# A graph network layer: who copies the gathered row, and who adds the adaptation

## The chip, the cores and the metric

The kernel runs on one core of a Trainium2 chip. The metric is the device time of one execution in microseconds (us). The core has five engines with queues of their own: TensorE (PE, with its weight loads shown as PEld), VectorE (DVE), ScalarE (ACT), GpSimd (POOL) and SyncE (SP). Each works through its instructions in the order in which they were written, and they wait for one another by semaphores.

## The reference

Four message-passing layers follow each other over the same 206,250 edges and 6,250 nodes, with 48 features. The change is in the first:

```
gate = silu(edge_attr @ W1.T + b1) @ W2.T + b2          # 48 values per edge
ei = emb[atom_z[src]]; ej = emb[atom_z[dst]]            # 32 values per edge
adapt_logit = sum(ei * (ej @ adaptW.T), axis=-1)        # one value per edge
gate = gate + adapt_logit
cw = where(distances < 6, 0.5 * (cos(pi * distances / 6) + 1), 0)
msg = gate * h[dst] * (cw * node_mult[dst])
agg = segment_sum(msg, src);  tot = segment_sum(node_mult[dst], src)
x = h + agg / clip(tot, 1e-8)                           # then a layer norm
```

## The kernel before, in words

`layer0` computes this layer in one software pipeline. It has two parts that run side by side.

- The *chunk* part takes 101 chunks (`NC`) of 2,048 edges in their input order. TensorE and ScalarE compute the gate (`hidden`, `gated`; L2004, L1928, L2012), VectorE multiplies it by the cutoff (`evacuate`, L2104) and GpSimd scatters the finished records to slots in memory, 16 indirect transfers a chunk (L2250).
- The *main* part takes the slots back. There are 98 half tiles (`NH`), each of 5 units (`Q0`), and a unit is 5 columns (`U0`) of 128 slots. For each unit VectorE builds three selection matrices (`build`: `oT_d` L2147, `oT_s` L2152, `oh` L2160). TensorE gathers, from a table split in three bf16 parts, the 81 values of the destination node (`hm`, L2043: 48 features, the multiplicity, 32 values of `ej @ adaptW.T`) and the 32 values `ei` of the source node (L2073). VectorE forms `product` (L2167), its sum `reduced` (L2173) and `adapted` (L2177). ScalarE adds that one value per edge to the 48 gates (`gate`, L1941, five instructions a unit). VectorE multiplies (`message`, L2129) and splits the result in three bf16 parts (`rest_of` L2133, `low_part` L2137). TensorE sums it by source node (`spread`, L2024) and VectorE adds that to the total (`add`, L2194).

The loop `over_ticks` sets the order. In one *tick* every engine does one chunk and one half tile that is 11 ticks older (`MAIN`), so that ticks 11 to 100 hold both, and the last eight ticks hold a half tile alone. Twenty ticks at the head are written out, and after them the loop body is four ticks. Inside a tick the step `k` runs from 0 to 4, one unit each. TensorE has its chunk work in steps 0 (`hidden`), 1 (`gated`, `hidden`) and 2 (`gated`, and the transposes L2061); VectorE scales the gates in steps 2 and 4.

`q` is the number of a unit. In step `q` before the change:

- TensorE gathers `hm(q)` into one of two PSUM buffers. It first waits for `msg_ready` of unit q-2, since `message` reads 49 of the 81 values in that buffer. Then it does its chunk work, `spread(q-3)` and `ei(q)`.
- ScalarE copies the last 32 values of `hm(q)` to `fj` (L1954), does its chunk work, and then `gate(q-1)`.
- VectorE does `build(q)`, `message(q-2)`, `product(q-1)`, `rest_of(q-2)`, `reduced(q-1)`, `low_part(q-2)`, `adapted(q-1)` and `add(q-4)`.

SyncE sends out `oT_s` and `oh` for later layers and loads the slots of a half tile (L1891), after a wait for `t_ready`, the semaphore of the gates.

Of the kernel before, what the change touches and what calls it, by code (L numbers as in the profile page):

```python
# [27 lines left out]
ALU = mybir.AluOpType  # L28
# [3 lines left out]
P = 128  # L32
# [1742 lines left out]
def layer0(nc, ctx, m, ins, dram):  # L1775
# [19 lines left out]
    three = [take(U0, 3, PART) for _ in range(Q0)]  # L1795
    msg, rest, low = ([a[:, :, i, 0:H + 1] for a in three] for i in range(3))
    parts = [high_halves(a) for a in three]
    fj, prod = [take(U0, G) for _ in range(Q0)], [take(U0, G) for _ in range(2)]
    adapt, adaptc = [take(U0) for _ in range(Q0)], [take(U0) for _ in range(Q0)]
    table = [take(3, TW + 1, dt=bf16) for _ in range(2)]  # L1800
    own = [take(3 * G, dt=bf16) for _ in range(2)]
# [25 lines left out]
    od_ready, os_ready, oh_ready, hm_ready, fj_ready, ei_ready = (  # L1827
        sem("od"), sem("os"), sem("oh"), sem("hm"), sem("fj"), sem("ei"))
# [12 lines left out]
    with nc.Block() as block:  # L1841
# [77 lines left out]
        def _(act):  # L1919
# [13 lines left out]
                    act.wait_ge(scattered[i], b * (16 * T))  # L1933
                nc.scalar.copy(edge[i][:, :, H:SLOTREC], narrow[i]).then_inc(filled, 1)

            def gate(q, o, k):
                act.wait_ge(adaptc_ready, q + 1)
                if not before(q, Q0):
                    act.wait_ge(msg_ready, q - (Q0 - 1))
                for e in range(U0):  # L1940
                    last = nc.scalar.activation(t[k][:, e, 0:H], rec[o][:, k * U0 + e, 0:H], ACT.Identity,  # L1941
                                                bias=adaptc[k][:, e:e + 1])
                last.then_inc(t_ready, 1)

            def step(n, u, s):
                main, chunk, turned = within(n, MAIN, NH + MAIN), within(n, 0, NC), within(n, ROWS, NH + ROWS)
                for k in range(Q0):
                    if main:
                        h, o, _, _ = late(n, u, s, MAIN)
                        q = h * Q0 + k  # L1950
                        act.wait_ge(hm_ready, q + 1)
                        if not before(q, Q0):
                            act.wait_ge(prod_ready, q - (Q0 - 1))
                        nc.scalar.copy(fj[k], hm[(o + k) % 2][:, :, H + 1:TW]).then_inc(fj_ready, 1)  # L1954
                    if chunk and k < 2:
                        hidden(n, k)
                    if chunk and k == 3:
                        fill(n, u * 2 + s // 2, s % 2)
                    if turned and k == 0:
                        hr, orow, wr, _ = late(n, u, s, ROWS)  # L1960
                        act.wait_ge(rec_in[orow], wr * 16 + 16)
                        if not before(hr, 4):
                            act.wait_ge(fields_out, (hr - 3) * 16)
                            act.wait_ge(msg_ready, (hr - 3) * Q0)
                        nc.scalar.copy(short[orow].rearrange("p (f c) -> p f c", c=HC),
                                       rec[orow][:, :, H:H + 4].rearrange("p c f -> p f c")).then_inc(short_ready, 1)
                    if turned and k == 1:
                        hr, orow, wr, _ = late(n, u, s, ROWS)
                        nc.scalar.copy(fields[orow], rec[orow][:, :, H:SLOTREC].rearrange("p c f -> p f c")).then_inc(fields_ready, 1)
                    if turned and k == 2:  # L1970
                        hr, orow, wr, _ = late(n, u, s, ROWS)
                        if not before(hr, 2):
                            act.wait_ge(rows_out, (hr - 1) * 16)
                        act.wait_ge(row_mm, hr + 1)
                        nc.scalar.copy(rowbuf[orow % 2][0:HC, :], row_ps).then_inc(row_copied, 1)
                    if within(n, BROADCAST, NH + BROADCAST) and s % 2 == BROADCAST % 2 and k == 4:
                        ht, ot, _, b = late(n, u, s, BROADCAST)
                        if before(ht, 1):
                            act.wait_ge(tables_done, 1)
                        if not before(ht, 4):  # L1980
                            act.wait_ge(hm_ready, (ht - 2) * Q0)
                            act.wait_ge(ei_ready, (ht - 2) * Q0)
                        nc.scalar.copy(table[ot // 2][:, :, 0:TW], m.t0[:, col(b), :, 0:TW].rearrange("p j a f -> p (j a) f")).then_inc(table_ready, 1)
                        nc.scalar.copy(own[ot // 2], m.emb3[:, col(b), :].rearrange("p j f -> p (j f)")).then_inc(table_ready, 1)
                    if main and not before(q, 1):
                        gate(q - 1, o if k else (o + 3) % 4, (k + 4) % Q0)
                if before(n, 2) and n == 1:
                    square_root(nc, act, m, var_ready, std_ready, 1)
            over_ticks(act, END, step)
            gate(LAST - 1, (NH - 1) % 4, 4)  # L1990

        @block.tensor
        def _(pe):
            pe.wait_ge(weights_in, 16 * 8)
# [33 lines left out]
            def step(n, u, s):  # L2028
# [6 lines left out]
                for k in range(Q0):  # L2035
                    if main:
                        q = h * Q0 + k
                        pe.wait_ge(od_ready, q + 1)
                        if not before(q, 2):
                            pe.wait_ge(msg_ready, q - 1)  # L2040
                        for e in range(U0):
                            for a in range(3):
                                last = nc.tensor.matmul(hm[(o + k) % 2][:, e, :], oT_d[k][:, e * P:(e + 1) * P],  # L2043
                                                        table[o // 2][:, a, 0:TW], start=(a == 0), stop=(a == 2))
                        last.then_inc(hm_ready, 1)
# [15 lines left out]
                            last = nc.tensor.transpose(row_ps[:, f * P:(f + 1) * P], short[orow][:, f * HC:(f + 1) * HC], m.ident_h[:, :])  # L2061
                        last.then_inc(row_mm, 1)
                    if main:
                        if not before(q, 3):
                            spread(q - 3, o if k >= 3 else (o + 3) % 4, (k + 2) % Q0)
                        pe.wait_ge(os_ready, q + 1)
                        if not before(q, 1):
                            pe.wait_ge(prod_ready, q)
# [8 lines left out]
            for q in range(LAST - 3, LAST):  # L2077
                spread(q, (NH - 1) % 4, q % Q0)

        @block.vector  # L2080
        def _(dve):
# [43 lines left out]
            def message(q, o, k):  # L2125
                dve.wait_ge(t_ready, q + 1)
                if not before(q, Q0):
                    dve.wait_ge(summed, q - (Q0 - 1))
                nc.vector.tensor_tensor(msg[k], hm[(o + k) % 2][:, :, 0:H + 1], t[k], ALU.mult).then_inc(msg_ready, 1)  # L2129

            def rest_of(q, k):
                dve.wait_ge(msg_ready, q + 1)
# [6 lines left out]
            def build(h, o, k, w, b):  # L2139
# [11 lines left out]
                    dve.sem_inc(m.dve_turns, 1)  # L2151
                nc.vector.tensor_scalar(oT_s[k], row_s[o % 2][:, part], m.node[:, 0:1], None, ALU.is_equal).then_inc(os_ready, 1)  # L2152
                if k == 0:
                    dve.wait_ge(short_ready, h + 1)
                    dve.wait_ge(fields_ready, h + 1)
                if not before(q, 2 * Q0):
# [6 lines left out]

            def product(q, k, i):
                dve.wait_ge(ei_ready, q + 1)
                dve.wait_ge(fj_ready, q + 1)
# [29 lines left out]
            def step(n, u, s):  # L2196
# [10 lines left out]
                for k in range(Q0):  # L2207
                    q = h * Q0 + k
                    build(h, o, k, w, b)
                    if not before(q, 2):  # L2210
                        message(q - 2, o if k >= 2 else o1, (k + 3) % Q0)
                    if not before(q, 1):
                        product(q - 1, (k + 4) % Q0, (o + k + 1) % 2)
                    if not before(q, 2):
                        rest_of(q - 2, (k + 3) % Q0)
                    if not before(q, 1):
                        reduced(q - 1, (k + 4) % Q0, (o + k + 1) % 2)
                    if not before(q, 2):
                        low_part(q - 2, (k + 3) % Q0)
# [8 lines left out]
            message(LAST - 2, o, 3)  # L2228
            product(LAST - 1, 4, (LAST - 1) % 2)
            rest_of(LAST - 2, 3)  # L2230
            reduced(LAST - 1, 4, (LAST - 1) % 2)
            low_part(LAST - 2, 3)
            adapted(LAST - 1, o, 4)
            add(LAST - 4, o, 1, b)
            message(LAST - 1, o, 4)
            rest_of(LAST - 1, 4)
            low_part(LAST - 1, 4)
            for k in range(2, Q0):
                add(LAST - Q0 + k, o, k, b)
            dve.wait_ge(added, LAST)  # L2240

# [785 lines left out]
```

## Time and profile before

| | us |
|---|---|
| median of 3 runs | 7620.07 |
| lowest and highest | 7604.93, 7625.35 |
| profiled execution | 7610.7 |
| its span, first to last instruction | 7608.9 |

| engine | busy us | share of the span |
|---|---|---|
| PE | 4704.9 | 62% |
| PEld | 4096.4 | 54% |
| DVE | 4993.7 | 66% |
| ACT | 1171.9 | 15% |
| POOL | 4384.2 | 58% |

The share of a whole span mixes stages with different limits. The stage of the first layer lies between about 308 and 3005 us, and only the rows of that stretch tell what a change in it is worth. A row of the timeline gives the start, the duration, the engine, the source line and the operation, and in brackets how long the engine had been idle and what ended the wait ("issue" means nothing that the profile shows). PEclk is the granted clock of TensorE as a share of 2.4 GHz; its levels are 0.5 and 1.0.

### The profile page before, as it was taken

Reading aid. Unit: us, or ns where it says so; the run is one execution under the profiler, and the core shown is the slowest. Engines: PE = TensorE matmul, PEld = TensorE weight load, DVE = VectorE, ACT = ScalarE, POOL = GpSimd, SP = SyncE. Lnnn points to the kernel's source line nnn. Section 1 sums busy time; section 2 is a strip of 40 time slices with the busy share of each in tenths; the row PEclk is TensorE's granted clock in tenths of the full one; section 3 lists DMA queues with packets and bytes.
Section 4 is the critical chain, followed back from the end, with each engine's and each line's share of the span. In section 5 each row is a group of like instructions: output and inputs, shape, how many; then the busy total and the mean of one; then the engine's idle time right before and its main releaser. Section 6 shows DMA issues by size and latency. Waiting matters only on the chain. (4 is left out here: it accounts for less than half of the span.)

```text
span 7608.9 us, 173252 instructions
## 1 busy us (share of the span) xinstructions
PE 4704.9 (62%) x56892; PEld 4096.4 (54%) x56895; DVE 4993.7 (66%) x13635; ACT 1171.9 (15%) x4073; POOL 4384.2 (58%) x5548
## 2 busy tenths in 40 slices
PE   0247666666666665777777779455555555557775
PEld 0125555555555554666666665454545545546665
DVE  9726666666666668899999992344444444449997
ACT  0014333333433333000000002000000000000000
POOL 5276666666666561355555550677777777764443
PEclk9995555555655555799999995555555555557777
DMA  9236566556655664233333321111111111113332
GB/s 403 80 104 206 190 193 195 190 191 196 197 191 189 192 194 160 102 119 119 119 119 119 118 86 63 24 20 20 20 20 20 20 20 20 20 47 124 122 123 84
DMA packets 450899, 901.39 MB, mean 118 GB/s; under 512 B 122550, under 2 KB 358102, under 8 KB 443766
## 3 DMA queue, kind: packets, MB, share of 16 engines
q1 hardware_dynamic: 337880, 734.51, 28.9%
q0 software_dynamic: 104992, 87.86, 5.7%
q10 hardware_dynamic: 7422, 71.72, 2.3%
q8 instruction: 285, 4.67, 0.3%
q14 instruction: 320, 2.62, 0.1%
HBM read 584.30 MB, written 309.44 MB: 117 GB/s over the span
## 5 line engine op out<-in xcount | busy, mean ns | idle before, releaser
L2250 POOL DMA_INDIRECT slots<-q_work x1616 | 1628.5, 1008 | 1110.1 <-DVE q_work L2104 608.2
L1148 POOL DMA_INDIRECT q_work<-table,q_row x1616 | 1534.4, 950 | 709.8 <-issue 492.2
L1225 PE MATMUL q_sum_ps<-q_work 128*128 128x48 f32 x4768 | 1051.5, 414 | 990.1 <-DVE q_acc L1169 990.1
L1225 PEld LDWEIGHTS q_sum_ps<-q_work 128*128 128x128 f32 x4768 | 1028.3, 332 | 1013.2 <-DVE q_work L1186 982.0
L2043 PE MATMUL z_hm_ps<-q_work 128*128 128x81 bf16 x7350 | 545.9, 257 | 812.0 <-DVE q_work L2129 798.2
L2043 PEld LDWEIGHTS z_hm_ps<-q_work 128*128 128x128 bf16 x7350 | 469.3, 133 | 852.1 <-issue 651.0
L2543 POOL TENSOR_TENSOR q_work<-q_work 128x144 f32<-128x144 f32 (+1 forms) x882 | 410.0, 465 | 885.2 <-DVE q_work L2496 885.2
L2455 PE MATMUL y_got_ps<-q_work 128*128 128x144 bf16 x9800 | 814.4, 236 | 157.5 <-DVE q_work L2487 151.3
L2455 PEld LDWEIGHTS y_got_ps<-q_work 128*128 128x128 bf16 x9800 | 665.6, 103 | 185.6 <-DVE q_work L2487 179.5
L2129 DVE TENSOR_TENSOR q_work<-z_hm_ps,q_work 128x245 f32<-128x245 f32 x490 | 202.1, 412 | 813.3 <-ACT q_work L1941 813.0
L1186 DVE TENSOR_SCALAR q_work<-q_iota,q_local,q_now 128x128 f32<-128x128 f32 x2384 | 654.0, 360 | 85.3 <-PE q_sum_ps L1225 58.0
L1941 ACT ACTIVATE q_work<-q_work 128x48 f32<-128x48 f32 x2450 | 604.6, 324 | 1.7 <-DVE q_work L2177 1.7
L2480 DVE TENSOR_SCALAR q_work<-q_work,q_number 128x1152 bf16<-128x1152 f16 (+1 forms) x1176 | 594.4, 564 | 9.6 <-DMA q_work<-slot_fields 6.4
L2896 POOL TENSOR_TENSOR q_work<-q_work 128x240 f32<-128x240 f32 x490 | 333.8, 681 | 434.5 <-DVE q_work L2857 434.5
L2423 PE MATMUL y_sums<-q_work 128*128 128x48 bf16 x7203 | 436.8, 201 | 182.1 <-POOL q_work L2549 180.8
L1178 DVE TENSOR_SCALAR q_local<-q_work,q_base 128x16 f32 (+1 forms) x149 | 41.8, 280 | 761.4 <-issue 728.3
L2423 PEld LDWEIGHTS y_sums<-q_work 128*128 128x128 bf16 x7203 | 368.5, 129 | 274.9 <-POOL q_work L2549 225.8
L2024 PEld LDWEIGHTS z_sum_ps<-q_work 128*128 128x128 bf16 x7350 | 377.5, 124 | 233.8 <-issue 184.0
L2487 DVE TENSOR_REDUCE q_work<-y_got_ps 128x144 f32<-128x432 f32 (+1 forms) x882 | 497.2, 564 | 0.8 <-PE y_got_ps L2455 0.5
L2849 DVE TENSOR_TENSOR q_work<-q_spread,q_work 128x640 bf16<-128x640 f16 x490 | 439.0, 896 | 5.6 <-ACT q_work L2789 5.6
L2807 PE MATMUL x_sums<-q_work 128*128 128x144 bf16 x2450 | 316.6, 274 | 186.5 <-DVE q_work L2862 172.7
L2012 PE MATMUL z_gate_ps<-z_w,q_work 113*128 113x96 f32 x1616 | 350.4, 387 | 117.0 <-ACT q_work L1928 117.0
(261 smaller groups left out, 7400.8 us busy)
## 6 DMA issues: line engine op xcount, KB each, us to landing
q_work<-slot_rows SPq DMA_DIRECT2D x294, 800.0 KB, 4.2
src_rows<-q_work SPq DMA_DIRECT2D x490, 160.0 KB
src_cols<-q_work SPq DMA_DIRECT2D x490, 160.0 KB
q_work<-src_cols SPq DMA_DIRECT2D x98, 800.0 KB, 4.4
q_work<-src_rows SPq DMA_DIRECT2D x98, 800.0 KB, 4.4
slots<-q_work ACTq DMA_DIRECT2D x50, 1400.0 KB, 36.1
q_work<-slots SPq DMA_DIRECT2D x98, 700.0 KB
q_work<-in_attr_q SPq DMA_DIRECT2D x202, 160.0 KB
```

The costliest lines, as they stand in the source:

```text
L1148: nc.gpsimd.indirect_dma_start(out=got[s][:, t, :], out_offset=None, in_=table, in_offset=bass.IndirectOffsetOnAxis(ap=row[s][:, t:t + 1], ...
L1186: last = nc.vector.tensor_scalar(onehot[:, t, :], m.iota[:, :], local[:, t:t + 1], now[:, s % 2, t:t + 1], ALU.is_equal, ALU.mult)
L1225: mm = nc.tensor.matmul(sum_ps[:, :], onehot[:, t, :], got[s][:, t, :], start=(t == 0), stop=(t == T - 1))
L1941: last = nc.scalar.activation(t[k][:, e, 0:H], rec[o][:, k * U0 + e, 0:H], ACT.Identity, bias=adaptc[k][:, e:e + 1])
L2043: last = nc.tensor.matmul(hm[(o + k) % 2][:, e, :], oT_d[k][:, e * P:(e + 1) * P], table[o // 2][:, a, 0:TW], start=(a == 0), stop=(a == 2))
L2250: nc.gpsimd.indirect_dma_start(out=dram.slots, out_offset=bass.IndirectOffsetOnAxis(ap=place[s][:, t:t + 1], axis=0), in_=edge[s % 2][:, t ...
L2423: last = nc.tensor.matmul(sums[:, c // 10, (c % 10) * H:(c % 10 + 1) * H], oh[o][:, (first + e) // U0, :, (first + e) % U0], parts[k][:, e ...
L2455: last = nc.tensor.matmul(got_ps[:, k % 3, e * 3 * H:(e + 1) * 3 * H], oT[cell][:, r, at:at + P], table[o // 2][:, r, :], start=(r == 0), ...
L2480: last = nc.vector.tensor_scalar(oT[cell][:, r, 0:size * P], rows[o][:, at * P:(at + size) * P], m.number[:, r:r + 1], None, ALU.is_equal)
L2487: nc.vector.reduce_sum(got[k][:, 0:size, :], got_ps[:, k % 3, 0:size * 3 * H].rearrange("p (t a f) -> p t f a", a=3, f=H), AX.X).then_inc( ...
L2543: nc.gpsimd.tensor_tensor(rest[k][:, 0:size, :], msg[k][:, 0:size, :], parts[k][:, 0:size, 0, :], ALU.subtract).then_inc(rest_ready, 1)
L2849: nc.vector.tensor_tensor(oh[k], m.spread[:, :, :], local[o][:, k * U0:(k + 1) * U0].unsqueeze(1).to_broadcast([P, P, U0]), ALU.is_equal). ...
```

## The change

ScalarE now copies all 81 values of `hm(q)` out of PSUM into a buffer `taken[k]`, one instruction of 128 x 405 values a unit, and signals `hm_taken`. TensorE waits for `hm_taken` of unit q-2 where it waited for `msg_ready`. The five additions of ScalarE are gone; VectorE adds the adaptation to all five columns of a unit in one instruction `gate` on 128 x 240 values, and `message` reads `taken` instead of PSUM. `gate(q-2)` stands where `message(q-2)` stood, and `message`, `rest_of` and `low_part` come one unit later, as do `spread` and `add`. VectorE also waits once a half tile for the slots themselves (`rec_in`).

```
-    fj, prod = [take(U0, G) for _ in range(Q0)], [take(U0, G) for _ in range(2)]
+    taken, prod = [take(U0, TW) for _ in range(Q0)], [take(U0, G) for _ in range(2)]
+    hj, fj = [a[:, :, 0:H + 1] for a in taken], [a[:, :, H + 1:TW] for a in taken]
...
@@ ScalarE
-            def gate(q, o, k):
-                act.wait_ge(adaptc_ready, q + 1)
-                if not before(q, Q0):
-                    act.wait_ge(msg_ready, q - (Q0 - 1))
-                for e in range(U0):
-                    last = nc.scalar.activation(t[k][:, e, 0:H], rec[o][:, k * U0 + e, 0:H], ACT.Identity,
-                                                bias=adaptc[k][:, e:e + 1])
-                last.then_inc(t_ready, 1)
...
                         act.wait_ge(hm_ready, q + 1)
                         if not before(q, Q0):
-                            act.wait_ge(prod_ready, q - (Q0 - 1))
-                        nc.scalar.copy(fj[k], hm[(o + k) % 2][:, :, H + 1:TW]).then_inc(fj_ready, 1)
+                            act.wait_ge(msg_ready, q - (Q0 - 1))
+                        nc.scalar.copy(taken[k], hm[(o + k) % 2]).then_inc(hm_taken, 1)
...
-                    if main and not before(q, 1):
-                        gate(q - 1, o if k else (o + 3) % 4, (k + 4) % Q0)
...
@@ TensorE
                         if not before(q, 2):
-                            pe.wait_ge(msg_ready, q - 1)
+                            pe.wait_ge(hm_taken, q - 1)
...
-                        if not before(q, 3):
-                            spread(q - 3, o if k >= 3 else (o + 3) % 4, (k + 2) % Q0)
+                        if not before(q, 4):
+                            spread(q - 4, o if k >= 4 else (o + 3) % 4, (k + 1) % Q0)
...
@@ VectorE
+            def gate(q, o, k):
+                dve.wait_ge(adaptc_ready, q + 1)
+                nc.vector.tensor_tensor(t[k][:, :, 0:H], rec[o][:, k * U0:(k + 1) * U0, 0:H],
+                                        adaptc[k].unsqueeze(2).to_broadcast([P, U0, H]), ALU.add).then_inc(t_ready, 1)
...
-                nc.vector.tensor_tensor(msg[k], hm[(o + k) % 2][:, :, 0:H + 1], t[k], ALU.mult).then_inc(msg_ready, 1)
+                nc.vector.tensor_tensor(msg[k], hj[k], t[k], ALU.mult).then_inc(msg_ready, 1)
...
                 if k == 0:
+                    dve.wait_ge(rec_in[o], w * 16 + 16)
...
                     build(h, o, k, w, b)
                     if not before(q, 2):
-                        message(q - 2, o if k >= 2 else o1, (k + 3) % Q0)
+                        gate(q - 2, o if k >= 2 else o1, (k + 3) % Q0)
+                    if not before(q, 3):
+                        message(q - 3, (k + 2) % Q0)
...
-                    if not before(q, 4):
-                        add(q - 4, o if k >= 4 else o1, (k + 1) % Q0, b if k >= 4 else b1)
+                    if not before(q, 5):
+                        add(q - 5, o1, k, b1)
```

VectorE, step 1 of a tick, before: the three matrices, then `message`, `product` and the rest. `z_t` is the semaphore that ScalarE raised after its additions.

```order
L2147 TENSOR_SCALAR q_work<-q_work,q_node 128x640 [waits z_hm]
L2152 TENSOR_SCALAR q_work<-q_work,q_node 128x640 [waits z_ei,z_os_out1]
L2160 TENSOR_TENSOR q_work<-q_spread,q_work 128x640 [waits z_summed,z_oh_out6]
L2129 TENSOR_TENSOR q_work<-z_hm_ps,q_work 128x5x49 [waits z_summed,z_t]
L2167 TENSOR_TENSOR q_work<-z_mix_ps,q_work 128x160 [waits z_fj,z_ei]
L2133 TENSOR_TENSOR q_work<-q_work 128x5x49 [waits z_msg]
L2173 TENSOR_REDUCE q_work<-q_work 128x5 [waits z_t,z_prod]
L2137 TENSOR_TENSOR q_work<-q_work 128x5x49 [waits z_rest]
L2177 TENSOR_TENSOR q_work<-q_work 128x5 [waits z_adapt]
L2194 TENSOR_TENSOR q_acc<-q_acc,z_sum_ps 128x250 [waits z_owned,z_summed,z_added]
```

The same step on VectorE after the change; its line numbers are those of the changed file (`gate` L2115, `message` L2122, `product` L2161).

```order
L2140 TENSOR_SCALAR q_work<-q_work,q_node 128x640 [waits z_hm]
L2145 TENSOR_SCALAR q_work<-q_work,q_node 128x640 [waits z_ei,z_os_out1]
L2154 TENSOR_TENSOR q_work<-q_spread,q_work 128x640 [waits z_summed,z_oh_out6]
L2115 TENSOR_TENSOR q_work<-q_work 128x5x48 [waits z_adaptc]
L2122 TENSOR_TENSOR q_work<-q_work 128x5x49 [waits z_summed,z_t]
L2161 TENSOR_TENSOR q_work<-z_mix_ps,q_work 128x160 [waits z_hm_taken,z_ei]
L2126 TENSOR_TENSOR q_work<-q_work 128x5x49 [waits z_msg]
L2167 TENSOR_REDUCE q_work<-q_work 128x5 [waits z_t,z_prod]
L2130 TENSOR_TENSOR q_work<-q_work 128x5x49 [waits z_rest]
L2171 TENSOR_TENSOR q_work<-q_work 128x5 [waits z_adapt]
L2188 TENSOR_TENSOR q_acc<-q_acc,z_sum_ps 128x250 [waits z_owned,z_summed,z_added]
```

There is one instruction more, and both `z_adaptc` and `z_t` are now raised by VectorE itself, in its step before.

TensorE, step 1 of a tick, before: the gather of `hm`, the chunk's two parts, `spread` and `ei`.

```order
L2043 MATMUL z_hm_ps<-q_work 128x81 [waits z_msg,z_od]
L2043 MATMUL z_hm_ps<-q_work 128x81 x14
L2012 MATMUL z_gate_ps<-z_w,q_work 128x96 [waits z_edge_ready,z_silu_done]
L2012 MATMUL z_gate_ps<-z_w,q_work 128x96 x3
L2004 MATMUL z_z_ps<-q_work,z_w 112x512 [waits z_silu_done]
L2024 MATMUL z_sum_ps<-q_work 128x50 [waits z_added,z_oh,z_lo]
L2024 MATMUL z_sum_ps<-q_work 128x50 x14
L2073 MATMUL z_mix_ps<-q_work 128x32 [waits z_prod,z_os]
L2073 MATMUL z_mix_ps<-q_work 128x32 x14
```

The same step on TensorE after the change (`hm` is L2031 there).

```order
L2031 MATMUL z_hm_ps<-q_work 128x81 [waits z_hm_taken,z_od]
L2031 MATMUL z_hm_ps<-q_work 128x81 x14
L2000 MATMUL z_gate_ps<-z_w,q_work 128x96 [waits z_edge_ready,z_silu_done]
L2000 MATMUL z_gate_ps<-z_w,q_work 128x96 x3
L1992 MATMUL z_z_ps<-q_work,z_w 112x512 [waits z_silu_done]
L2012 MATMUL z_sum_ps<-q_work 128x50 [waits z_added,z_oh,z_lo]
L2012 MATMUL z_sum_ps<-q_work 128x50 x14
L2061 MATMUL z_mix_ps<-q_work 128x32 [waits z_prod,z_os]
L2061 MATMUL z_mix_ps<-q_work 128x32 x14
```

The order on TensorE is the same; the semaphore in front of the gather is another, and `spread` works on the unit before.

## Rows read from the trace of the kernel before

**Rows 1.** One source line, all its instructions: L2104, which scales the gates; durations, first and last start.

```profile
L2104 DVE TENSOR_TENSOR q_work<-z_gate_ps,q_work x202: 543/550/559, 308.4 to 2858.5; 128x384 f32<-128x384 f32 x101
```

**Rows 2.** Busy time of each engine by stretch; the first row names the columns.

```profile
core 0: us, PE busy (x) PEld busy (x) DVE busy (x) ACT busy (x) POOL busy (x), PEclk, DMA share, GB/s
1000.00:1500.00 500.00, 338.31 (x4733) 278.20 (x4734) 307.24 (x1001) 193.92 (x702) 307.27 (x309) 0.56 0.60 192
...
2870.00:3010.00 140.00, 88.28 (x1760) 83.49 (x1758) 114.63 (x387) 65.07 (x255) 8.17 (x9) 0.51 0.57 189
```

**Rows 3.** Waits from 1000 to 2000 us: who waited for whom, us in total, times, longest.

```profile
DVE q_work L2129 <- ACT q_work L1941: 337.1, 171, 4.6
PE z_hm_ps L2043 <- DVE q_work L2129: 320.9, 192, 5.5
...
DVE q_work L2147 <- issue: 34.3, 9, 4.2
```

**Rows 4.** Timeline, ring of a short unit: start us, us, engine, line, operation, [idle before].

```profile
2020.38 0.41 DVE L2129 TENSOR_TENSOR q_work<-z_hm_ps,q_work 128x245 f32<-128x245 f32 x1 [2.25 <-ACT q_work L1941]
...
2020.93 1.18 PE L2043 MATMUL z_hm_ps<-q_work 128*128 128x81 bf16 x15 [1.19 <-DVE q_work L2129]
2020.94 0.41 DVE L2133 TENSOR_TENSOR q_work<-q_work 128x245 f32<-128x245 f32 x1
2021.26 0.32 DVE L2173 TENSOR_REDUCE q_work<-q_work 128x5 f32<-128x160 f32 x1
...
2022.23 0.29 ACT L1954 COPY q_work<-z_hm_ps 128x160 f32<-128x160 f32 x1 [1.89 <-PE z_hm_ps L2043]
...
2022.62 1.23 ACT L1941 ACTIVATE q_work<-q_work 128x48 f32<-128x48 f32 x5
...
2023.88 0.41 DVE L2129 TENSOR_TENSOR q_work<-z_hm_ps,q_work 128x245 f32<-128x245 f32 x1 [0.53 <-ACT q_work L1941]
```

**Rows 5.** Timeline, ring of a unit that also carries a hidden layer.

```profile
2009.07 0.41 DVE L2129 TENSOR_TENSOR q_work<-z_hm_ps,q_work 128x245 f32<-128x245 f32 x1 [2.48 <-ACT q_work L1941]
...
2009.63 0.73 PE L2043 MATMUL z_hm_ps<-q_work 128*128 128x81 bf16 x15 [1.76 <-DVE q_work L2129]
...
2012.21 0.69 ACT L1928 ACTIVATE q_work<-z_z_ps,z_b1c 112x512 f32<-112x512 f32 x1 [1.45 <-PE z_z_ps L2004]
...
2013.24 1.24 ACT L1941 ACTIVATE q_work<-q_work 128x48 f32<-128x48 f32 x5
...
2014.52 0.41 DVE L2129 TENSOR_TENSOR q_work<-z_hm_ps,q_work 128x245 f32<-128x245 f32 x1 [2.06 <-ACT q_work L1941]
```

**Rows 6.** Timeline of TensorE, parts of a unit's step at the lower clock.

```profile
2004.81 2.03 PE L2004 MATMUL z_z_ps<-q_work,z_w 104*112 104x512 f32 x2
...
2015.08 1.18 PE L2043 MATMUL z_hm_ps<-q_work 128*128 128x81 bf16 x15 [1.95 <-DVE q_work L2129]
...
2016.06 2.00 PE L2012 MATMUL z_gate_ps<-z_w,q_work 113*128 113x96 f32 x8
...
2018.52 0.82 PE L2024 MATMUL z_sum_ps<-q_work 128*128 128x50 bf16 x15
...
2019.17 0.58 PE L2073 MATMUL z_mix_ps<-q_work 128*128 128x32 bf16 x15
```

**Rows 7.** Timeline of ScalarE while the scatter of GpSimd sets the pace, at the start of the stage.

```profile
433.55 0.31 ACT L1934 COPY q_work<-q_work 128x128 f32<-128x128 f32 x1 [15.01 <-DMA slots<-q_work]
...
516.46 0.31 ACT L1934 COPY q_work<-q_work 128x128 f32<-128x128 f32 x1 [11.70 <-DMA slots<-q_work]
```

**Rows 8.** The scatter L2250 from 1000 to 2000 us: busy and mean, idle before by releaser; then min/median/max.

```profile
L2250 POOL DMA_INDIRECT slots<-q_work x614 | 612.7, 998 | 388.9 <-DVE q_work L2104 204.0 <-issue 184.9
...
L2250 POOL DMA_INDIRECT slots<-q_work x614: 963/969/1527, 999.0 to 1999.3; - x154
```

**Rows 9.** Timeline of VectorE, two units in a row after the last chunk.

```profile
2994.66 0.41 DVE L2129 TENSOR_TENSOR q_work<-z_hm_ps,q_work 128x245 f32<-128x245 f32 x1 [0.25 <-ACT q_work L1941]
...
2997.90 0.41 DVE L2129 TENSOR_TENSOR q_work<-z_hm_ps,q_work 128x245 f32<-128x245 f32 x1 [0.27 <-ACT q_work L1941]
```

More of the change, by code:

```diff
@@ L1826, in layer0 @@
         sem("const"), sem("short"), sem("fields"), sem("row_mm"), sem("row_copied"), sem("rows_out"), sem("fields_out"), sem("table"))
-    od_ready, os_ready, oh_ready, hm_ready, fj_ready, ei_ready = (
-        sem("od"), sem("os"), sem("oh"), sem("hm"), sem("fj"), sem("ei"))
+    od_ready, os_ready, oh_ready, hm_ready, hm_taken, ei_ready = (
+        sem("od"), sem("os"), sem("oh"), sem("hm"), sem("hm_taken"), sem("ei"))
     prod_ready, adapt_ready, adaptc_ready, t_ready, msg_ready = (
@@ L1989, in _ @@
             over_ticks(act, END, step)
-            gate(LAST - 1, (NH - 1) % 4, 4)
         @block.tensor
@@ L2076, in _ @@
             over_ticks(pe, END, step)
-            for q in range(LAST - 3, LAST):
+            for q in range(LAST - 4, LAST):
                 spread(q, (NH - 1) % 4, q % Q0)
@@ L2123, in nodes, with message @@
                     nc.vector.engine_nop().then_inc(tables_done, 1)
-            def message(q, o, k):
+            def gate(q, o, k):
+                dve.wait_ge(adaptc_ready, q + 1)
+                nc.vector.tensor_tensor(t[k][:, :, 0:H], rec[o][:, k * U0:(k + 1) * U0, 0:H],
+                                        adaptc[k].unsqueeze(2).to_broadcast([P, U0, H]), ALU.add).then_inc(t_ready, 1)
+            def message(q, k):
                 dve.wait_ge(t_ready, q + 1)
@@ L2165, in product @@
                 dve.wait_ge(ei_ready, q + 1)
-                dve.wait_ge(fj_ready, q + 1)
+                dve.wait_ge(hm_taken, q + 1)
                 nc.vector.tensor_tensor(prod[i], ei, fj[k], ALU.mult).then_inc(prod_ready, 1)
@@ L2210, in step @@
                     if not before(q, 2):
-                        message(q - 2, o if k >= 2 else o1, (k + 3) % Q0)
+                        gate(q - 2, o if k >= 2 else o1, (k + 3) % Q0)
+                    if not before(q, 3):
+                        message(q - 3, (k + 2) % Q0)
                     if not before(q, 1):
                         product(q - 1, (k + 4) % Q0, (o + k + 1) % 2)
-                    if not before(q, 2):
-                        rest_of(q - 2, (k + 3) % Q0)
+                    if not before(q, 3):
+                        rest_of(q - 3, (k + 2) % Q0)
                     if not before(q, 1):
                         reduced(q - 1, (k + 4) % Q0, (o + k + 1) % 2)
-                    if not before(q, 2):
-                        low_part(q - 2, (k + 3) % Q0)
+                    if not before(q, 3):
+                        low_part(q - 3, (k + 2) % Q0)
                     if not before(q, 1):
                         adapted(q - 1, o if k >= 1 else o1, (k + 4) % Q0)
-                    if not before(q, 4):
-                        add(q - 4, o if k >= 4 else o1, (k + 1) % Q0, b if k >= 4 else b1)
+                    if not before(q, 5):
+                        add(q - 5, o1, k, b1)
                     if chunk and k in (2, 4):
@@ L2227, in _ @@
             o, b = (NH - 1) % 4, NT - 1
-            message(LAST - 2, o, 3)
             product(LAST - 1, 4, (LAST - 1) % 2)
-            rest_of(LAST - 2, 3)
             reduced(LAST - 1, 4, (LAST - 1) % 2)
-            low_part(LAST - 2, 3)
             adapted(LAST - 1, o, 4)
[L2234 to L2238, printed above, removed]
+            gate(LAST - 2, o, 3)
+            gate(LAST - 1, o, 4)
+            for k in (2, 3, 4):
+                message(LAST - Q0 + k, k)
+                rest_of(LAST - Q0 + k, k)
+                low_part(LAST - Q0 + k, k)
+            for k in range(Q0):
                 add(LAST - Q0 + k, o, k, b)
```

## The prediction

> **What bounds the kernel now.** I read the stages first, then the waits inside the stage that changes, then single rings of work, because the share of a whole span says nothing about one stage. The change touches only the first layer. Its ticks 11 to 100, which hold a chunk and a half tile each, run from the gates of chunk 10 at 516.5 us [rows 7] to those of chunk 100 at 2858.5 us [rows 1]: 2342 us for 90 ticks, 26.0 us a tick. That is the number that the change can move; the other stages hold no edited line.
>
> In that stage no engine is full. Of 500 us TensorE is busy 338, VectorE 307, GpSimd 307 [rows 2]. The waits say what the rest is [rows 3]: VectorE stands 337 us of 1000 before `message` for ScalarE's `gate`, and TensorE 321 us before the gather `hm` for VectorE's `message`. These two waits form a ring: `message(q-2)` frees the PSUM buffer, TensorE gathers `hm(q)`, ScalarE, which works in order, first copies from `hm(q)` and only then does `gate(q-1)`, and `message(q-1)` needs that. The rows of a short unit show it: `message` at 2020.38, gather at 2020.93, copy at 2022.23, `gate` 2022.62 to 2023.85, next `message` at 2023.88, 3.50 us for a unit [rows 4]. Where ScalarE also has to wait for the hidden layer of the chunk, the ring takes 5.45 us [rows 5]. So the stage is bound by a ring through three engines, not by work.
>
> **What each engine needs without the ring.** These are the bounds that decide the forecast.
>
> GpSimd: 614 scatters cost 612.7 us busy and 184.9 us of issue [rows 8], 1.30 us each, 16 a chunk: 20.8 us a tick. It waits another 204.0 of 1000 us for VectorE, 5.3 us a tick, together the 26.0. That GpSimd holds such a pace shows at the start of the stage, before any half tile: ScalarE there waits for the scatters to land, at 433.55 and, four chunks later, at 516.46 [rows 7], 20.7 us a chunk, branches of its loop included.
>
> VectorE: after the last chunk two units lie 3.24 us apart, with 0.26 us of waiting [rows 9], so 2.98 us of work a unit, 14.9 a tick. Two scalings of the gates at 0.55 [rows 1] make 16.0, which is also 307.24 of 500 us [rows 2] at 26.0 us a tick. The branch at the end of the loop body costs 34.3 us of 1000 [rows 3], 0.9 a tick.
>
> TensorE at 1.2 GHz, start to start in rows 6: gather 0.98, `spread` 0.65, `ei` 0.58, so 2.2 us in steps 3 and 4; the hidden layer adds 2.03 in step 0 (4.2); a `gated` of 2.00 and a hidden layer in step 1 (6.2); a `gated` and the transposes, 0.46 up to the start of `spread`, in step 2 (4.7). Together 19.5 us. The stage ran at a mean of 0.56 of full clock [rows 2], mostly at the lower level of 1.2 GHz with patches at 2.4 GHz: the same gather takes 1.18 us [rows 6] and 0.73 us behind a dense stretch [rows 5].
>
> **The change part by part.**
>
> ScalarE loses five additions, 1.23 us a unit [rows 4], and its copy grows from 160 to 405 values. The trace has no copy of 405 from PSUM; 160 take 0.29 us [rows 4] and 512, with an activation, 0.69 [rows 5], and between them 405 would take 0.57, an estimate, certainly under 0.69. ScalarE ends with less work, off the path. Cost nothing, and if the copy were 0.69, still nothing: TensorE needs it only two units later.
>
> TensorE now waits for that copy of unit q-2, which ends about 0.7 us behind `hm(q-2)`. A whole step of TensorE lies between. The 8.3 us a tick before `hm` (320.9 of 1000) vanish as a wait for `message`. What is late next is `oT_d(q)`, the first operation of VectorE's step, and before `ei(q)` the `product(q-1)`.
>
> VectorE gains one addition of 128 x 240 values a unit. The nearest row is `rest_of`, a float32 operation with two inputs in SBUF on 245 values: 0.41 us, and the next starts 0.32 us after it [rows 4]. So 0.32 x 5 = 1.6 us a tick. The lower bound is 0.30 and the upper the full 0.41, 2.1 a tick. `message` reads SBUF instead of PSUM, 0.41 against 0.41 for `rest_of`: nothing. Its 8.8 us a tick of waiting for ScalarE go. VectorE then needs 16.0 + 1.6 + 0.9 = 18.5 us a tick.
>
> The later `message`, `rest_of`, `low_part`, `spread` and `add` keep their distance to each other, one unit later: no time in the loop, about 2 us once at the end. `rec_in` waits for a load that ScalarE's own copies of the same slots already waited for a tick earlier: nothing; if it did wait, everything of VectorE behind it would. SyncE's load of the slots waits for `t_ready` of the last unit of an earlier half tile; ScalarE raised it at the end of the tick's first ring, some 5.5 us in [rows 5]; VectorE does it in its step 1, 3.3 + 1.3 + 0.4 = 5.0 us in. So the stores of `oT_s` and `oh` that are queued behind that wait on SyncE are no later than now, and their buffers are wanted a tick later.
>
> **Do TensorE and VectorE keep out of each other's way?** `product` of a step needs `ei` of TensorE's step before, and TensorE's step needs `oT_d`, 2.0 us behind VectorE's last `product` (2.5 over a scaling of the gates). So either can be about one step ahead. I walk one tick at 1.2 GHz from `product` in step 3 at 0, with 3.3 us for a VectorE step and 0.5 for a scaling. `product` of step 4 at 3.3, of step 0 at 7.1. TensorE's step 0 starts on `oT_d` at 5.8 and ends at 10.0; `product` of step 1 at 10.4; TensorE's step 1 ends at 16.2, `product` of step 2 there; TensorE's step 2 ends at 20.9 and `product` of step 3 follows. 20.9 us a tick, 21.8 with VectorE's branch. At 2.4 GHz all steps of TensorE are shorter than VectorE's and the tick is VectorE's 18.5.
>
> So the ring gives way to two bounds close together: GpSimd's 20.8 and this chain between 18.5 and 21.8, depending on the clock. At the clock mix of before the chain is below GpSimd. GpSimd has a chunk in hand when VectorE is late by a few us at a branch, so the two add little to each other. I take 21.3 us, GpSimd's 20.8 plus half a microsecond for ticks in which the chain is the later one.
>
> **The sum.** 90 x (26.0 - 21.3) = 423 us. The last eight half tiles are bound by VectorE already at 3.24 us a unit [rows 9]; 2.98 + 0.32 = 3.30 there costs 0.06 x 40 = 2.4 us, about what their longer first steps give back. 7610.7 - 423 = 7188 us for the profiled execution, which lies 9 us below the median of the runs, so 7190.
>
> **Rivals.**
>
> *The chain is the bound.* TensorE never leaves 1.2 GHz, its own branch, now hidden in the ring, costs as much as VectorE's (0.9 a tick), and ten handovers a tick cost 0.05 each: 21.8 + 0.9 + 0.5 = 23.2 us, 7610.7 - 2.8 x 90 = 7359. For it: the mean clock of 0.56, and no row shows TensorE's branch apart from other waits. Against it: rows 5 show that dense work brought the clock up, and the work now gets denser.
>
> *GpSimd's scatters get slower.* They take 963 ns at least, 969 in the median and 998 in the mean, 1527 at most [rows 8]; the 35 ns above the least are what other engines cost them now, 0.6 us a tick. VectorE gets ten more operations a tick that read two inputs from SBUF (`gate`, and `message`). If each held up a scatter for its whole 0.41 us, GpSimd would need 20.8 + 4.1 = 24.9 us: 7610.7 - 1.1 x 90 = 7512. The Trainium skill speaks for it ("SBUF — State Buffer", section "SBUF: two separate sides"): VectorE with two SBUF inputs and a GpSimd operation that reads SBUF take an exclusive lock in turn, for a whole instruction. In this trace ten such operations (`rest_of`, `low_part`), five `oh` and ten matrices a tick together cost GpSimd at most the 0.6 us, so by the rows ten more cost 0.2 to 0.3, which is inside my half microsecond.
>
> *Slower than before.* The same contention the other way round: VectorE waits for the scatter that runs. It would have 25 operations with two SBUF inputs a tick (`oh`, `gate`, `message`, `rest_of`, `low_part`), a scatter runs 0.97 of each 1.27 us, and half of 0.97 x 0.76 is 0.37 us each, 9.2 in all: 18.5 + 9.2 = 27.7 us a tick and 7610.7 + 1.7 x 90 = 7764. It decides from 0.30 us an operation. Against it: `rest_of` takes 0.41 us beside scatters [rows 4], and the units of rows 9, where GpSimd is busy 8 of 140 us [rows 2], show the same 0.41 us for `message`.
>
> *It does not do what it says.* ScalarE's copy stands behind its silu, its other copies and their waits; if TensorE met that queue at each gather, the ring would only have changed its name and the time stay within 0.3% of 7610. For that the copy would have to come two TensorE steps late, 4.4 us at least; in rows 4 it starts right at the end of the gather.
>
> **How the numbers follow.** Forecast (tick 20.6 to 22.2): 0.72. Chain: 0.17. Slower scatters: 0.06. No effect: 0.03. Slower: 0.02. The low end of the range is a tick of 20.6, just below GpSimd's 20.7: 7125. The high end takes in the chain with all its extras, 23.4: 7375. A measurement of this kernel can tell 0.3%, 23 us, from no change. Faster holds the first three cases, 0.95; same 0.03; slower 0.02.
>
> **What the new profile would show.** The gates of successive chunks some 21.3 us apart; no wait of VectorE for ScalarE in this stage; GpSimd's wait for VectorE down from 204 to under 30 us in 1000; waits of ScalarE and VectorE for the landing of scatters, as in rows 7, inside the main ticks; the new addition at 0.40 us and the copy at 0.57; TensorE over 75% busy or at a higher clock. If GpSimd still waits 2 us a tick the chain is the bound; if its mean scatter is over 1.05 us it is the port. A tick over 24 us would make the forecast wrong.

## The result, and the profile after

The changed kernel takes 7340.38 us in the median of four runs (7323.68 to 7346.65), before 7622.71 (7604.93 to 7629.02) on the same chip: a ratio of 0.963, 95% interval 0.9607 to 0.9653. The forecast was 7190 with a range of 7125 to 7375. The time lies inside; the gain is 282 us where 430 were forecast.

The profiled span went from 7608.9 to 7344.9 us, 264.0 less. The stage of the first layer holds all of it. Its end is the last `add`, at 3007.1 us before and here, in the same view of the line:

```profile
L2188 DVE TENSOR_TENSOR q_acc<-q_acc,z_sum_ps x490: 362/402/417, 546.9 to 2741.2; 128x250 f32<-128x250 f32 x147, 128x200 f32<-128x200 f32 x17
```

2741.2, 265.9 us earlier. The gates of chunk 100 now start at 2601.3 (2858.5 in [rows 1]):

```profile
L2092 DVE TENSOR_TENSOR q_work<-z_gate_ps,q_work x202: 539/556/560, 308.2 to 2601.3; 128x384 f32<-128x384 f32 x101
```

From 516.5 us on, that is 2084.8 us for 90 ticks, 23.2 us a tick (26.0 before, 21.3 forecast): 257 of the 266 us. (2858.5 and 2601.3 are starts of the second half of chunk 100, and 516.5 is that of the first half of chunk 10; the first half of chunk 100 starts at 2849.2 and 2594.3, so a tick from like to like is 25.9 us before and 23.1 now.) The last eight half tiles give the other 9: 139.9 us from there to the end, 148.6 before.

The stretches that answer to [rows 2], same columns (us, then busy us of PE, PEld, DVE, ACT, POOL with counts, clock, DMA share, GB/s):

```profile
1000.00:1500.00 500.00, 325.33 (x5344) 274.77 (x5343) 373.75 (x1231) 119.20 (x257) 381.20 (x348) 0.69 0.67 217
```

VectorE went from 307 to 374 of 500 us and GpSimd from 307 to 381; TensorE does more units in less busy time, at a mean granted clock of 0.69 where it was 0.56. The waits that answer to [rows 3]:

```profile
PE z_hm_ps L2031 <- DVE q_work L2140: 336.7, 119, 11.0
POOL slots L2245 <- issue: 232.0, 677, 5.6
...
DVE q_work L2092 <- issue: 100.2, 22, 6.1
DVE q_work L2140 <- issue: 84.6, 11, 8.8
...
DVE q_work L2092 <- DMA slots<-q_work: 45.7, 10, 5.8
...
POOL slots L2245 <- DVE q_work L2092: 4.3, 14, 0.3
```

The ring is gone. `message` has no wait left at all; 337 us in 1000 stood there. GpSimd's wait for VectorE fell from 204 to 4.3 us. VectorE now waits in front of the gates (L2092) for scatters to land, 45.7 us by name and part of the 100.2 under "issue", as only the first ten ticks did before. TensorE's 337 us before the gather are now for `oT_d`: it is fed by a VectorE that is held by GpSimd. So GpSimd is the bound, as forecast. But its own instruction is not what it was [rows 8]:

```profile
L2245 POOL DMA_INDIRECT slots<-q_work x691 | 765.0, 1107 | 236.3 <-issue 232.0 <-DVE q_work L2092 4.3
```

```profile
L2245 POOL DMA_INDIRECT slots<-q_work x691: 965/970/2284, 999.1 to 1999.0; - x173
```

The least and the median are the old ones (965 and 970 ns; 963 and 969 before), the mean is 1107 instead of 998 and the longest 2284 instead of 1527. 16 scatters of 1.107 us and their issue, 232.0 / 691 = 0.336 each, make 23.1 us, the tick. The timeline shows two of the long ones:

```profile
2008.71 0.54 DVE L2154 TENSOR_TENSOR q_work<-q_spread,q_work 128x640 bf16<-128x640 f16 x1
...
2009.18 0.40 DVE L2115 TENSOR_TENSOR q_work<-q_work 128x240 f32<-128x240 f32 x1
2009.28 1.47 POOL L2245 DMA_INDIRECT slots<-q_work  x1 [0.30 <-issue]
...
2009.50 0.40 DVE L2122 TENSOR_TENSOR q_work<-q_work 128x245 f32<-128x245 f32 x1
...
2009.83 0.31 DVE L2161 TENSOR_TENSOR q_work<-z_mix_ps,q_work 128x160 f32<-128x160 f32 x1
...
2012.32 2.10 POOL L2245 DMA_INDIRECT slots<-q_work  x1 [0.30 <-issue]
2012.39 0.54 DVE L2154 TENSOR_TENSOR q_work<-q_spread,q_work 128x640 bf16<-128x640 f16 x1
...
2012.86 0.40 DVE L2115 TENSOR_TENSOR q_work<-q_work 128x240 f32<-128x240 f32 x1
2013.17 0.40 DVE L2122 TENSOR_TENSOR q_work<-q_work 128x245 f32<-128x245 f32 x1
...
2013.50 0.31 DVE L2161 TENSOR_TENSOR q_work<-z_mix_ps,q_work 128x160 f32<-128x160 f32 x1
...
2014.72 0.97 POOL L2245 DMA_INDIRECT slots<-q_work  x1 [0.30 <-issue]
```

VectorE's `oh` (L2154), `gate` (L2115) and `message` (L2122) stand in a row, and each reads two inputs from SBUF; `product` (L2161) behind them reads PSUM. The scatter that starts at 2009.28, inside `gate`, takes 1.47 us and ends 0.85 us after `message`; the one at 2012.32, just before `oh`, takes 2.10 and ends, too, 0.85 us after `message`. Both look as if held until the row of three was over. Counted over the scatters of 1000 to 2000 us: 4 of 614 took 1.35 us or more before, 74 of 691 do now, 44 of them over 1.8. Each of these 74 ends 0.84 to 0.86 us after the end of a `message`, and each of the 4 of before ends 0.84 us after an `oh`.

Not every scatter that meets a row is held to its end. Of those over 1 us, 89 ended 0.84 to 0.86 us after `message`, and they hold 73 of the 96 us by which the scatters of this stretch exceed 0.966 us each. Another 76 ended as long after `oh`, and 23 after `gate`, although the next operation of the row had begun. The instant of the start decides: a scatter that starts 0.24 us before `oh` takes 2.27 us, one that starts 0.26 us into it takes 1.12.

### The profile page after: what moved, and what is told of

It is laid out like the page before. It is cut to its first block and busy times, and to the rows that moved or that the text cites. A ratio compares the mean times of both kernels' runs of the same rounds, so it can differ in the third digit from the quotient of the medians.

```text
span 7344.9 us, 170865 instructions
## 1 busy us (share of the span) xinstructions
PE 4478.2 (61%) x56894; PEld 3933.7 (54%) x56895; DVE 5134.5 (70%) x14125; ACT 717.0 (10%) x1623; POOL 4542.3 (62%) x5548
## 5 line engine op out<-in xcount | busy, mean ns | idle before, releaser
L2245 POOL DMA_INDIRECT slots<-q_work x1616 | 1782.4, 1103 | 717.3 <-issue 538.7
L2031 PE MATMUL z_hm_ps<-q_work 128*128 128x81 bf16 x7350 | 509.3, 246 | 751.9 <-DVE q_work L2140 749.3
L2538 POOL TENSOR_TENSOR q_work<-q_work 128x144 f32<-128x144 f32 (+1 forms) x882 | 410.0, 465 | 856.0 <-DVE q_work L2491 856.0
L2031 PEld LDWEIGHTS z_hm_ps<-q_work 128*128 128x128 bf16 x7350 | 430.4, 126 | 782.4 <-DVE q_work L2140 485.4
L1186 DVE TENSOR_SCALAR q_work<-q_iota,q_local,q_now 128x128 f32<-128x128 f32 x2384 | 653.0, 359 | 71.2 <-PE q_sum_ps L1225 51.6
L2092 DVE TENSOR_TENSOR q_work<-z_gate_ps,q_work 128x384 f32<-128x384 f32 x202 | 110.9, 552 | 497.9 <-issue 323.4
L2544 POOL TENSOR_TENSOR q_work<-q_work 128x144 f32<-128x144 f32 (+1 forms) x882 | 415.0, 471 | 0.2
L2012 PE MATMUL z_sum_ps<-q_work 128*128 128x50 bf16 x7350 | 390.2, 210 | 5.5 <-DVE q_acc L2188 5.3
```

The costliest lines, as they stand in the source:

```text
L1186: last = nc.vector.tensor_scalar(onehot[:, t, :], m.iota[:, :], local[:, t:t + 1], now[:, s % 2, t:t + 1], ALU.is_equal, ALU.mult)
L2012: last = nc.tensor.matmul(sum_ps[:, (o + k) % 2, e * PART:(e + 1) * PART], oh[(o % 2) * Q0 + k][:, :, e], parts[k][:, e, a, :], start=(a = ...
L2245: nc.gpsimd.indirect_dma_start(out=dram.slots, out_offset=bass.IndirectOffsetOnAxis(ap=place[s][:, t:t + 1], axis=0), in_=edge[s % 2][:, t ...
L2544: nc.gpsimd.tensor_tensor(low[k][:, 0:size, :], rest[k][:, 0:size, :], parts[k][:, 0:size, 1, :], ALU.subtract).then_inc(lo_ready, 1)
```

## The experiments

All were timed in three rounds against the kernel before; ratios are to it.

**split: the row broken up.** The changed kernel with the same instructions; on VectorE `gate` goes up between `oT_d` and `oT_s`, and `message` goes behind `product`.

```
 nc.vector.tensor_scalar(oT_d[k], ...).then_inc(od_ready, 1)
+if not before(q, 2):
+    gate(q - 2, o if k >= 2 else (o + 3) % 4, (k + 3) % Q0)
...
-gate(q - 2, ...); message(q - 3, ...); product(q - 1, ...); rest_of; reduced; low_part; adapted; add
+product(q - 1, ...); message(q - 3, ...); reduced; rest_of; add; low_part; adapted
```

> The changed kernel with another order on VectorE: gate stands between the two selection matrices oT_d and oT_s, and message behind product, so that oh, gate and message, three operations in a row that read two inputs from SBUF, are apart. Same instructions. Theory 'port' (GpSimd is the bound at 23.1 us a tick because its scatters, 1.107 us in the mean, wait for runs of such operations): the scatter's mean falls to 1.03 to 1.05 us, the tick to about 22.0, the time to 7240 (7215 to 7275). Theory 'density' (scatters are slower because all engines are busier): mean stays at 1.10, time within 20 us of 7340. Theory 'chain' (TensorE and VectorE with their branches are the bound): within 20 us of 7340 too, or longer, since message comes later; the scatters' mean may fall without effect.

Measured: 7241.99 us (7238.60 to 7246.45), ratio 0.9503 (0.9487 to 0.9518), 98 us below the changed kernel. The scatters:

```profile
L2245 POOL DMA_INDIRECT slots<-q_work x733 | 750.1, 1023 | 251.3 <-issue 247.6 <-DVE q_work L2092 3.7
```

```profile
L2245 POOL DMA_INDIRECT slots<-q_work x733: 965/972/1503, 999.5 to 1999.4; - x184
```

1.023 us, and 10 of 733 at 1.35 us or more, none over 1.8. Not one instruction was added or taken; the order alone gives a third of what the change gave. The time is the one that "port" gave and the mean a little below its 1.03 to 1.05. "Density" and "chain" fall. The shorter scatters account for 16 x (1.107 - 1.023) = 1.3 us a tick; the tick fell by 1.2 us (last gates at 2496.8 us instead of 2601.3).

**half_after: GpSimd relieved.** The changed kernel with 8 of 16 scatters a chunk (the other records are not written).

```
-for t in range(T):
+for t in range(T // 2):
```

with the waits on `scattered` halved in step.

> The changed kernel with 8 of the 16 scatters of each chunk left out (half of the records of the first layer are not written). Theory 'port', with GpSimd as the bound: the tick falls from 23.1 us to what VectorE and TensorE allow, 18.5 to 21.8 by the walk in the prediction, about 20.3: 7340 - 90 x 2.8 = 7090 (6930 to 7230). Theory 'chain': no change, 7320 to 7345.

Measured: 6913.42 us (6910.73 to 6914.79), ratio 0.9072 (0.9057 to 0.9087), below the stated range. GpSimd does wait for VectorE now:

```profile
POOL slots L2245 <- DVE q_work L2092: 412.0, 52, 16.8
...
DVE q_work L2140 <- issue: 96.1, 12, 9.3
...
DVE q_work L2161 <- PE z_mix_ps L2061: 5.4, 10, 1.5
```

```profile
L2245 POOL DMA_INDIRECT slots<-q_work x413 | 489.1, 1184 | 527.3 <-DVE q_work L2092 412.0 <-issue 115.3
```

413 scatters, 8 a tick, are 51.6 ticks in 1000 us: 19.4 us a tick, inside the 18.5 to 21.8 of the walk and near its VectorE end; TensorE holds up `product` by 5.4 us in 1000. What the expectation forgot is the head of the stage, whose first chunks GpSimd paces: ScalarE's fill of chunk 10 comes at 428.8 us instead of 516.5. That is 88 us, and 90 x (23.2 - 19.4) is 342, together 430 of the 427 measured. So GpSimd was the bound, with 3.8 us a tick on top of the rest. The scatters that are left are slower in the mean, 1.184 us: the row of three is still there, in more steps per 1000 us, and 77 of 413 took 1.35 us or more.

**gate_alone and copy_alone: each part of the change by itself.** In gate_alone VectorE adds in one operation, which stands between `oT_d` and `oT_s` as in split, and the rest is as before:

```
-    for e in range(U0): last = nc.scalar.activation(t[k][:, e, 0:H], rec..., bias=adaptc[k][:, e:e + 1])
+    nc.vector.tensor_tensor(t[k][:, :, 0:H], rec..., adaptc[k] broadcast, ALU.add)   # after oT_d, unit q-2
```

> The kernel before with one part of the change: VectorE adds the adaptation in one operation (placed between oT_d and oT_s); ScalarE copies only the 32 values, message still reads PSUM, and TensorE still waits for message. If taking ScalarE's additions out of the ring is what gives the gain, and the release of the PSUM buffer by a copy gives little: 7240 to 7330, scatters at 1.03 us since message does not read two inputs from SBUF. If the release by the copy is what matters: the ring message, gather, ei, product stays and the time is over 7450.

Measured: 7261.04 us (7256.29 to 7263.57), ratio 0.9530 (0.9514 to 0.9546). In copy_alone ScalarE copies the whole row and keeps its additions, and VectorE keeps the order of before:

```
-    nc.scalar.copy(fj[k], hm[(o + k) % 2][:, :, H + 1:TW])      # TensorE waits for msg_ready
+    nc.scalar.copy(taken[k], hm[(o + k) % 2])                   # TensorE waits for this copy
```

> The kernel before with the other part: ScalarE copies the whole row and TensorE waits for that copy, message reads SBUF, but ScalarE still does the five additions, and the order on VectorE is that of before. If the release of the buffer matters most: 7340 to 7420 (message waits for ScalarE's gate some 1 to 2 us in the steps with a hidden layer). If ScalarE's additions are the costly link: above 7500.

Measured: 7246.78 us (7237.32 to 7252.10), ratio 0.9510 (0.9494 to 0.9526), below the range that was expected. Either part alone breaks the ring: in gate_alone `message` waits for nobody, and in copy_alone TensorE does not wait for `message`. Either alone is also faster by 79 to 94 us than both together in the changed kernel. That comes from the order on VectorE and not from having both: split has both and takes 7241.99 us, 19 less than gate_alone, whose `gate` stands in the same place, and about as much as copy_alone. The expectation of gate_alone, that the copy gives little, fell with copy_alone; that ScalarE's additions are the costly link fell too. In both of them GpSimd's wait for VectorE is as small as in the changed kernel, so GpSimd is the bound there as well, and its scatters are shorter:

```profile
L2248 POOL DMA_INDIRECT slots<-q_work x725 | 751.8, 1037 | 249.3 <-issue 242.9 <-DVE q_work L2092 6.4
```

```profile
L2251 POOL DMA_INDIRECT slots<-q_work x727 | 750.0, 1032 | 251.1 <-issue 247.1 <-DVE q_work L2105 4.0
...
L2251 POOL DMA_INDIRECT slots<-q_work x727: 965/970/1944, 999.9 to 1999.7; - x182
```

In gate_alone `oh` stands alone, and in copy_alone `oh` and `message` are a row of two; 20 and 14 scatters took 1.35 us or more. The five additions on ScalarE, which looked like the costly link, cost copy_alone only this on VectorE:

```profile
DVE q_work L2130 <- ACT q_work L1942: 97.7, 88, 1.7
```

**twice_gate and twice_product: the row made longer, and work added beside it.**

```
+    nc.vector.tensor_tensor(spare[k], rec..., adaptc[k] broadcast, ALU.add)           # twice_gate
     nc.vector.tensor_tensor(t[k][:, :, 0:H], rec..., ...).then_inc(t_ready, 1)
...
+    nc.vector.tensor_tensor(spare[k][:, :, 0:G], ei, fj[k], ALU.mult)                 # twice_product
     nc.vector.tensor_tensor(prod[i], ei, fj[k], ALU.mult).then_inc(prod_ready, 1)
```

> The changed kernel with gate done twice in a row on VectorE, the first time into a spare buffer that nobody reads. The run of operations with two inputs from SBUF grows from oh, gate, message (1.3 us) to 1.6 us. Theory 'port': the scatters that wait for its end wait longer, their mean goes from 1.107 to about 1.17 us, the tick by 16 x 0.06 = 1.0 us or more, the time from 7340 to 7430 (7390 to 7480). Theory 'slack' (VectorE has over 2 us a tick to spare, and what it does in them costs nothing): 7340 to 7350.

> The changed kernel with product done twice in a row, the first time into the spare buffer. It reads PSUM and one SBUF input, and stands behind the run, so the run keeps its length while VectorE gets 1.2 us a tick more work. Theory 'port': the scatters keep 1.10 us and the time stays at 7340 to 7355. If instead more work on VectorE of any kind slows the stage: 7400 or more, like twice_gate.

Measured: twice_gate 7403.15 us (7390.09 to 7408.37), ratio 0.9714 (0.9698 to 0.9730); twice_product 7353.68 (7340.06 to 7356.35), ratio 0.9641 (0.9625 to 0.9657).

```profile
L2250 POOL DMA_INDIRECT slots<-q_work x687: 965/972/2600, 999.2 to 1999.9; - x172
```

```profile
L2249 POOL DMA_INDIRECT slots<-q_work x695: 965/1032/2252, 999.6 to 1999.2; - x174
```

The work beside the row cost 13 us in the medians, less than the 0.3% (23 us) that a measurement can tell. The tail, where VectorE is the bound, explains 9 (0.23 x 40), and the last gates come at 2598.8 us, no later than the 2601.3 of the changed kernel. Its scatters are no slower in the mean, 1.090 us, but they are spread otherwise: the median rose from 0.970 to 1.032 us, while 42 took 1.35 us or more instead of 74. The longest is unchanged, as is the row. The longer row cost 63 us, and the longest scatter grew from 2.28 to 2.60 us, by the length of one `gate`. But its mean rose only from 1.107 to 1.115, not to 1.17. In the profiled runs the span grew by 43 us: 13 in the tail (0.32 x 40) and 26 in the 90 ticks (last gates at 2627.0 us). So the length of the row sets how long the unlucky scatter waits, while how many are unlucky depends on how the two engines' steps fall against each other: 86 took 1.35 us or more, but 27 over 1.8, where the changed kernel had 74 and 44. The expectation had the first and not the second: the time fell into its range, but not by the mean that it gave. Theory "slack" falls.

The longest scatter follows the length of the row through four kernels: 1.53 us with a row of one (before; at most 1.57 in the others that have none longer), 1.94 of two (copy_alone), 2.28 of three (changed), 2.60 of four (twice_gate). An operation of the row starts some 0.32 us after the one before it. Over the ten profiled kernels 342 scatters of 1000 to 2000 us took 1.35 us or more, and every one ends 0.84 to 0.86 us after the last operation of such a row (`adapted`, on 5 values, not counted). No operation with an input in PSUM, or with only one tensor input, ends at that distance before any of the 342.

**copy_split: the best version.** copy_alone with `product` between `oh` and `message`.

```
-message(q - 2, ...); product(q - 1, ...); rest_of; reduced; low_part; adapted; add
+product(q - 1, ...); message(q - 2, ...); reduced; rest_of; adapted; add; low_part
```

> The kernel copy_alone with product moved between oh and message on VectorE, so that no more than one large operation with two SBUF inputs stands in a row. Theory 'port': the scatters' mean goes from 1.032 to 1.01 us, the tick down by 0.3 us, 7247 to about 7220 (7200 to 7240). If ScalarE's additions, for which message waits 98 us in 1000, hold this kernel up: 7247 or more, since adapted and low_part come in another order.

Measured: 7199.12 us (7197.90 to 7202.48), ratio 0.9445 (0.9429 to 0.9460): 141 us below the changed kernel and 48 below copy_alone, 1 us under the stated range.

```profile
L2251 POOL DMA_INDIRECT slots<-q_work x742 | 742.5, 1001 | 258.4 <-issue 253.2 <-DVE q_work L2105 5.2
```

1.001 us, about the mean of the kernel before. 16 x (1.032 - 1.001) is 0.5 us a tick, 45 us. The wait of `message` for ScalarE was no obstacle.

**split_long: eight ticks in the loop body.**

```
-with eng.Fori(HEAD // 4, rounds) as v:      # four ticks
+with eng.Fori(0, (rounds - HEAD // 4) // 2) as v:   # eight ticks
```

> The kernel split with eight ticks in the loop body where there were four, on all engines. In split GpSimd pauses for some 5 us each 150 us with no releaser that the profile shows, 0.7 us a tick. If these pauses come from the branches at the end of the loop body, half of them go: 7242 to about 7215. If they have another cause: 7235 to 7245, and they keep their distance of about 150 us.

Measured: 7240.87 us (7238.27 to 7244.28), ratio 0.9498 (0.9482 to 0.9514), as split. GpSimd's pauses keep their length and distance (two of them here, with the idle time in brackets):

```profile
1239.52 1.19 POOL L2246 DMA_INDIRECT slots<-q_work  x1 [5.26 <-issue]
...
1392.85 1.21 POOL L2246 DMA_INDIRECT slots<-q_work  x1 [5.58 <-issue]
```

153 us apart, seven ticks. They are not the branches. They follow the count of the scatters and not the time: in split and split_long each comes 112 scatters (7 x 16) after the last one, and in the changed kernel, whose ticks are longer, it is 112 or 224 again, 162 to 166 us for 112. They cost up to 0.7 us a tick in every kernel here that GpSimd bounds; their cause stays open.

## Why the prediction was right, and where it was short

The time lies in the range, the ring went and GpSimd is the bound, as forecast. But the tick of 23.1 us lies outside the 20.6 to 22.2 of the case that had 0.72. What happened is the rival "GpSimd's scatters get slower", which had 0.06 and a price of 7512 us, outside the range. The sign that the prediction gave for it, a mean scatter over 1.05 us, came true. The range reached 7340 only because its upper end was drawn for another rival, the chain with all its extras, at the same 23 us a tick. That part of the hit is luck.

**The ring goes: right.** Forecast: no wait of VectorE for ScalarE, GpSimd's wait for VectorE under 30 us in 1000. Measured: none, and 4.3.

**VectorE's and ScalarE's new work: right.** `gate` takes 398 ns and the next operation starts 0.32 us after it; the copy of 405 values takes 497 ns, less than the 570 estimated:

```profile
L1946 ACT COPY q_work<-z_hm_ps 128x405 f32<-128x405 f32 x215 | 106.9, 497 | 611.4 <-PE z_hm_ps L2031 483.4 <-DVE q_work L2122 125.4 <-issue 2.6
...
L2115 DVE TENSOR_TENSOR q_work<-q_work 128x240 f32<-128x240 f32 x215 | 85.5, 398 | 0.0
```

**The walk of TensorE and VectorE (18.5 to 21.8 us): right.** half_after shows 19.4, without GpSimd's limit.

**The last eight half tiles: nearly.** Forecast about nothing, measured 9 us of gain.

**GpSimd's tick: the term that was mis-sized.** The prediction took 20.8 us for GpSimd, from its durations before, and half a microsecond on top for ticks in which the chain is late; it measured 23.1. The scatters' mean gives 16 x (1.107 - 0.998) = 1.7 us of the 2.3 above 20.8, and the issue, 0.336 each instead of 0.301, the other 0.6, mostly the pauses, which no longer fall into waits of GpSimd. So 257 us went from the ticks where 423 were forecast. These 166 us, less the 9 of the last half tiles, make up all but 2 us of the distance between the profiled execution, 7346.65 us, and the 7188 of the sum. (The sum says that its 7188 lies 9 us below the median and should then have ended at 7197, not at 7190.) The rival "GpSimd's scatters get slower" had the right mechanism at 0.06. Its upper price of 24.9 was too high and the price that I chose, 0.2 to 0.3 us, was too low (the scatters took 1.7), because both counted the operations one by one: ten more a tick, each as harmful as the ones before. split has the same ten and costs 1.2 us less a tick (22.0). What hurt most was that three of them stood in a row. In the kernel before, `message` read PSUM and closed the row behind `oh`. The order before and after was in front of me, and the step "`message` reads SBUF instead of PSUM: nothing" looked at VectorE's time and not at what the operand in PSUM did for GpSimd.

The Trainium skill ("SBUF — State Buffer", section "SBUF: two separate sides") states an exclusive lock for a whole instruction. The measured scatters agree with it in kind, since every long one ends 0.84 to 0.86 us after the end of such an operation. But 89 scatters of the changed kernel ended only behind the last operation of a *row*, after up to three of them, and 99 got away between two, so that an estimate from one instruction at a time was too low. That it is this lock, and no other thing that the two engines share, no run here shows.

**Slower than before, and no effect:** neither happened; `rest_of` stayed at 0.40 us beside the scatters, so VectorE did not pay for the contention.

## What to carry to other kernels

When a ring of waits goes, the next bound is an engine whose durations were measured while others still paced it; look at what its neighbour's new operations do to it. Operations of VectorE with two SBUF inputs cost a GpSimd that issues indirect transfers little one at a time (a mean of 1.001 to 1.037 us) and much in a row (1.107): put one that reads PSUM between them. And where two edits each cut the same ring, try each alone and the order too: one alone was worth 358 or 372 us, both together 282, both with the row broken up 377, and the copy alone with its row broken up 424.

## What the runs showed that I had not expected

- The order of the same VectorE instructions moved GpSimd's scatter from 1.107 to 1.023 us in the mean, and the time by 98 us.
- GpSimd pauses 4 to 7 us every 112 scatters (seven ticks, 150 to 168 us), whatever the length of the loop body.
- TensorE's mean granted clock rose from 0.56 to 0.69 with a busy share that did not rise (338 and 325 of 500 us); no run here shows why.
